# A transformer layer on eight cores: feed-forward rows centred only, the inverse deviation applied to the result, x turned in halves, one projection ahead of the first scores

**Profile.** How to read it: one execution, slowest core, us unless ns; L and a number is a source line. 1 busy time by engine, 2 the same in 40 slices (tenths; PEclk the granted TensorE clock), 3 DMA queues, 4 the chain that set the end, 5 groups by cost and what they waited for, 6 DMA issues and landing times.

```text
span 357.3 us, 6657 instructions; the slowest of 8 cores (355.4 to 357.3 us)
## 1 busy us (share of the span) xinstructions
PE 339.0 (95%) x2636; PEld 302.1 (85%) x2636; DVE 253.4 (71%) x400; ACT 207.9 (58%) x389; POOL 67.1 (19%) x82
## 2 busy tenths in 40 slices
PE   6787899999899999999999999999999999969996
PEld 6655688789898899899899899989989987758984
DVE  6999988557688378478658837837856868995623
ACT  3976743356778187367638728727755847733510
POOL 1600000002241032023013105103301412172000
PEclk9999999999999999999999999999999999989999
DMA  6950367945436735825653553573474425852103
GB/s 157 307 156 2 76 141 207 309 156 172 139 125 180 212 120 163 231 83 165 189 172 122 175 179 120 173 235 104 147 215 131 139 98 174 224 161 87 61 0 117
DMA packets 20543, 54.71 MB, mean 153 GB/s; under 512 B 6176, under 2 KB 7712, under 8 KB 20384
## 3 DMA queue, kind: packets, MB, share of 16 engines
q1 hardware_dynamic: 20512, 54.28, 50.2%
HBM read 51.13 MB, written 2.10 MB: 149 GB/s over the span
## 4 chain that ended last, share of the span: by engine, by line
PE 86%; DVE 10%; issue 1%; ACT 1%; DMA 1%; POOL 0%; DVEq 0%
PE acc L864 13%; PE acc L866 12%; PE acc L865 12%; PE proj L866 11%; PE proj L864 11%; PE proj L865 11%; PE score L970 4%; DVE lt L391 2%; PE pair L669 2%; PE turn L979 2%; PE res L655 2%; PE turn L864 1%; PE turn L866 1%; PE turn L865 1%; DVE wl L1191 1%
## 5 line engine op out<-in xcount | busy, mean ns | idle before, releaser
L1191 DVE TENSOR_TENSOR wl<-raw,wh 128x1024 fp32r<-128x1024 f32 x86 | 106.0, 1247 | 19.8 <-ACT wh L1055 18.9
L1055 ACT ACTIVATE wh<-raw 128x1024 fp32r<-128x1024 f32 x88 | 91.5, 1056 | 30.5 <-PE acc L866 27.7
L864 PE MATMUL proj<-xh,wh 128*128 128x256 f32 x336 | 97.2, 289 | 0.0
L866 PE MATMUL proj<-xh,wl 128*128 128x256 f32 x336 | 95.0, 283 | 0.0
L865 PE MATMUL proj<-xl,wh 128*128 128x256 f32 x336 | 94.9, 283 | 0.0
L865 PEld LDWEIGHTS proj<-xl,wh 128*128 128x128 f32 x336 | 64.3, 191 | 0.4
L864 PEld LDWEIGHTS proj<-xh,wh 128*128 128x128 f32 x336 | 64.3, 191 | 0.4
L866 PEld LDWEIGHTS proj<-xh,wl 128*128 128x128 f32 x336 | 64.2, 191 | 0.0
L1101 ACT ACTIVATE prob<-prob,stat 128x128 f32<-128x128 f32 x64 | 24.9, 391 | 54.0 <-DVE stat L1273 54.0
L827 POOL TENSOR_TENSOR rot<-rot,sinr 128x256 f32<-128x256 f32 x40 | 32.4, 810 | 114.2 <-ACT rot L1095 114.0
L864 PE MATMUL acc<-wh,oh 128*128 128x512 f32 x128 | 50.4, 394 | 0.0
(11 more groups left out here) (190 smaller groups left out, 489.4 us busy)
## 6 DMA issues: line engine op xcount, KB each, us to landing
raw<-in_stream SPq DMA_DIRECT2D x92, 512.0 KB, 5.0
qsc<-qsc SPq DMA_DIRECT2D x4, 256.0 KB, 4.1
h_rows<-hx SPq DMA_DIRECT2D x4, 256.0 KB, 3.5
h<-h_rows SPq DMA_DIRECT2D x4, 256.0 KB, 4.2
out<-h SPq DMA_DIRECT2D x3, 256.0 KB, 2.6
bias<-in_bias SPq DMA_DIRECT2D x1, 512.0 KB, 4.2
steps<-in_steps SPq DMA_DIRECT2D x1, 384.0 KB, 4.8
out<-h SPq DMA_DIRECT2D x2, 128.0 KB, 1.9
```

The source lines that it names most:

```text
L864: mm(out, wah, bh, start=start, stop=False)
L866: return mm(out, wal, bh, start=False, stop=stop)
L1055: nc.scalar.activation(dst, src, ACT.Copy).then_inc(done, 1)
L1191: v.tensor_tensor(dst, src, hi.bitcast(F32), ALU.subtract).then_inc(done, 1)
```

**Old kernel.**

| | before |
|---|---|
| median time, 3 runs | 360.49 us (360.41 to 377.78) |
| time of the profiled execution | 359.05 us |
| span of its slowest core | 357.3 us |
| span of the eight cores | 355.4 to 357.3 us |
| TensorE busy (matmuls) | 339.0 us, 95% |
| TensorE weight loads | 302.1 us, 85% |
| VectorE busy | 253.4 us, 71% |
| ScalarE busy | 207.9 us, 58% |
| GpSimd busy | 67.1 us, 19% |

**Task.**

```python
def _layernorm(x, axis=-1, eps=1e-05):
    m = jnp.mean(x, axis=axis, keepdims=True)
    v = jnp.var(x, axis=axis, keepdims=True)
    return (x - m) / jnp.sqrt(v + eps)

def _L0_ffn_ref(x, W, bias, A, Bf, coeffs, scales):
    out = jnp.einsum('bsd,od->bso', x, W) + bias
    xa = jnp.einsum('bsd,erd->ebsr', x, A)
    w = coeffs * scales
    upd = jnp.einsum('ebsr,eor,e->bso', xa, Bf, w)
    return out + upd

h = _L0_tok_ref(L0_tok_log_dt, x, L0_tok_B, L0_tok_inv_A_real, L0_tok_A_imag, 1024)
# attention: 32 query heads, 8 key heads of 128, rotary, causal, output projection wo
h = h + _L0_attn_ref(_layernorm(h, axis=-1), L0_attn_wq, L0_attn_wk, L0_attn_wv, L0_attn_wo)
h = h + _L0_ffn_ref(_layernorm(h, axis=-1), L0_ffn_W, L0_ffn_bias, L0_ffn_A, L0_ffn_Bf, L0_ffn_coeffs, L0_ffn_scales)
```

**Change tried.** The feed-forward input is `h - mean` alone. The residual add returns the sum of its result, half by half, and the mean is made from the two sums; ScalarE squares the centred rows with a sum; the inverse deviation, made from it, multiplies `acc` in the last operation. x is turned and split in four pieces, (block, half), and the first four chunks of W start on half 0. All splits are ScalarE's and VectorE's, and the bias is added by VectorE. Seven split buffers replace five, and the bias is loaded later. One projection of the next group runs ahead of the first scores. In the values' stage `turn_scales` runs one block later, and more splits run ahead of the statistics. Every `wh[:, slot, x]` becomes `wh[slot][:, x]` (not shown).

```diff
-NRAW, NSPLIT = 6, 5
+NRAW, NSPLIT = 6, 7
+BIAS_AT = 40
-POOL_LOW = (FFN_CHUNK + 1, FFN_CHUNK + 3)
...
+        def turn_order(b, i):
+
+            return BPC * i + b + 1
...
         def _(sp):
-            sp.wait_ge(h_in, 16 * NPC)
-            sp.dma_start(bias[:], ins["bias"]).then_inc(bias_in, 16)
             for i in range(NRAW, NCHUNKS):
 
+                if i == BIAS_AT:
+                    sp.dma_start(bias[:], ins["bias"]).then_inc(bias_in, 16)
                 split_done(sp, i - NRAW)
...
# GpSimd
-            for i in POOL_LOW:
-
-                pool.wait_ge(w_hi, i + 1)
-                g.tensor_tensor(wl[:, i % NSPLIT, :], raw[:, i % NRAW, :], wh[:, i % NSPLIT, :].bitcast(F32),
-                                ALU.subtract).then_inc(pool_lo, 1)
-            for b in range(BPC):
-
-                pool.wait_ge(bias_in, 16)
-                pool.wait_ge(xn_ready, 2 * b + 2)
-                g.tensor_tensor(h[:, b, :], h[:, b, :], bias[:], ALU.add).then_inc(hb_ready, 1)
...
# TensorE
-            def turn_x(n):
-                if n == 2:
+            def turn_x(b, i):
+                if b == 0:
                     pe.wait_ge(proj_free, JQ * NKV)
-                if n == 3:
+                else:
                     pe.wait_ge(score_free, BPC * NKV)
                     pe.wait_ge(o_lo, BPC * NKV)
-                for i in range(2):
-                    pe.wait_ge(xn_ready, 2 * (n - BPC) + i + 1)
...
+                pe.wait_ge(xn_ready, 2 * b + i + 1)
...
-                    if part == 1 and norm == 0:
-                        turn_scales()
                     for b in range(BPC):
+                        if norm == 0 and part == 1 and b == BPC - 1:
+                            turn_scales()
...
-                            pe.wait_ge(x_lo, 2 * (norm - BPC + b) + part + 1)
+                            pe.wait_ge(x_lo, turn_order(b, part))
                         order = [(half, j) for half in range(HALVES) for j in range(4)]
-                        if part == 0 and (b == BPC - 1 or norm == 0):
+                        if part == 0 or norm == 1:
 
                             order.sort(key=lambda hj: hj[1])
-                        for half, j in order:
-                            if part == 0 and b == 0 and (half, j) == turn_at:
-                                turn_x(norm + 1)
+                        for place, (half, j) in enumerate(order):
+                            if part == 0 and (b, place) in turns:
+                                turn_x(*turns[b, place])
...
-            for step in range(NKV):
+            project(JQ)
+            scores(0)
+            project(JQ + 1)
+            scores(1)
+            project(JQ + 2)
+            turn_probs(0)
+            project(JQ + 3)
+            attend(0)
+            project(JQ + 4)
+            turn_probs(1)
+            wo_units(0, [(0, 0), (1, 0)])
+            attend(1)
+            wo_units(0, [(2, 0), (0, 1), (1, 1), (2, 1), (3, 0), (3, 1)])
+
+            for step in range(1, NKV):
...
             wo_units(NKV - 1, [(2, 0), (3, 0)])
-            wo_units(NKV - 1, [(hq, 1) for hq in range(GQ - 1)])
-            turn_x(2)
-            wo_units(NKV - 1, [(GQ - 1, 1)])
-            token_major(ffn_chunk, 2, None, (1, 2))
+            wo_units(NKV - 1, [(hq, 1) for hq in range(GQ - 2)])
+            turn_x(0, 0)
+            wo_units(NKV - 1, [(hq, 1) for hq in range(GQ - 2, GQ)])
+            token_major(ffn_chunk, 1, None, {(0, 5): (1, 0), (1, 2): (0, 1), (1, 4): (1, 1)})
...
# ScalarE
+            def squares(b):
+
+                act.wait_ge(xn_ready, 2 * b + 2)
+                spare = prob[:].rearrange("q u h s -> q (u h s)") if b == 0 else qT[:, 0].rearrange("q h s -> q (h s)")
+                nc.scalar.activation(spare, xn[:, b, :], ACT.Square,
+                                     accum_out=square_sum[:, b:b + 1]).then_inc(squared, 1)
...
-            load_sqrt()
-            while n_split < FFN_CHUNK + 2:
-                split()
-            deviation(2)
             split()
             split()
-            x_high(2)
+            x_high(0, 0)
             split()
+            split()
+            x_high(1, 0)
+            split()
+            x_high(0, 1)
+            x_high(1, 1)
+            squares(0)
+            squares(1)
+            deviation(2)
             deviation(3)
-            x_high(3)
...
# VectorE
-            def normalise(n):
-                b = n % 2
-                r = rstd[:, b:b + 1]
-                inverse_deviation(n)
-                dve.wait_ge(inv_std, n + 1)
+            def centre(b):
+
+                dve.wait_ge(h_added, HALVES * (b + 1))
+                v.tensor_scalar(mean2[:, b:b + 1], h_sum[:, b, 0:1], h_sum[:, b, 1:2], 1.0 / D,
+                                ALU.add, ALU.mult).then_inc(mean_ready, 1)
+                dve.wait_ge(mean_ready, b + 1)
                 for i in range(2):
                     x = slice(i * BANK, (i + 1) * BANK)
-                    v.tensor_scalar(xn[:, b, x], h[:, b, x], mv[:, b, 0:1], r,
-                                    ALU.subtract, ALU.mult).then_inc(xn_ready, 1)
+                    v.tensor_scalar(xn[:, b, x], h[:, b, x], mean2[:, b:b + 1], None, ALU.subtract).then_inc(xn_ready, 1)
+
+            def variance(b):
+                dve.wait_ge(squared, b + 1)
+                v.tensor_scalar(rstd[:, b:b + 1], square_sum[:, b:b + 1], 1.0 / D, EPS,
+                                ALU.mult, ALU.add).then_inc(var_ready, 1)
...
-                    v.tensor_tensor(x, x, acc[:, b, half, :], ALU.add).then_inc(h_added, 1)
+                    v.scalar_tensor_tensor(x, x, 1.0, acc[:, b, half, :], ALU.mult, ALU.add,
+                                           accum_out=h_sum[:, b, half:half + 1]).then_inc(h_added, 1)
...
-                v.tensor_tensor(x, x, acc[:, b].rearrange("q z o -> q (z o)")[:, cols], ALU.add).then_inc(res_ready, 1)
+                v.scalar_tensor_tensor(x, acc[:, b].rearrange("q z o -> q (z o)")[:, cols], rstd[:, b:b + 1], x,
+                                       ALU.mult, ALU.add).then_inc(res_ready, 1)
...
             add_attention(0)
-            statistics(2)
-            normalise(2)
-            while n_split < FFN_CHUNK + 4:
-                split()
-            x_low(2)
+            centre(0)
+            split()
+            x_low(0, 0)
+            split()
             add_attention(1)
-            statistics(3)
-            normalise(3)
-            x_low(3)
+            centre(1)
+            split()
+            x_low(1, 0)
+            add_bias(0)
+            split()
+            x_low(0, 1)
+            x_low(1, 1)
+            split()
+            add_bias(1)
+            variance(0)
+            variance(1)
+            inverse_deviation(2)
+            inverse_deviation(3)
```

More of the change, by code:

```diff
@@ L77 @@
 RESULTS[-1:] = [(BPC - 1, slice(BANK + x.start, BANK + x.stop)) for x in LAST_PIECES]
-def w_lo_count(i):
-    return i + 1 - sum(j <= i for j in POOL_LOW)
 def kq_chunk(g):
@@ L715, in s4d, with transformer @@
     return emit
-def transformer(nc, ins, kept, ctx, out_dram):
+def transformer(nc, ins, kept, ctx, out_dram, h_dram):
     h, raw, raw_in, lora_w = kept.h, kept.raw, kept.raw_in, kept.lora_w
@@ L726, in sem @@
         return ctx.enter_context(nc.semaphore(name))
+    low_slots = [(sb(f"wh{i}", [P, D], F32R), sb(f"wl{i}", [P, D], F32R)) for i in range(EARLY_SPLITS, NSPLIT)]
     xn = sb("xn", [P, 2, D])
@@ L732, in transformer @@
     mv = sb("mv", [P, 2, 2])
+    h_sum, mean2, square_sum = sb("h_sum", [P, BPC, HALVES]), sb("mean2", [P, BPC]), sb("square_sum", [P, BPC])
     rstd = sb("rstd", [P, 2])
@@ L743, in transformer @@
     oh, ol = sb("oh", [P, 2, BPC, GQ * SEQ], F32R), sb("ol", [P, 2, BPC, GQ * SEQ], F32R)
-    sb("gap", [P, GAP])
-    wh, wl = sb("wh", [P, NSPLIT, D], F32R), sb("wl", [P, NSPLIT, D], F32R)
+    high = [(sb(f"wh{i}", [P, D], F32R), sb(f"wl{i}", [P, D], F32R)) for i in range(EARLY_SPLITS)]
+    wh, wl = zip(*(high + low_slots))
     xh, xl = sb("xh", [P, A8, TOK], F32R), sb("xl", [P, A8, TOK], F32R)
@@ L758, in transformer @@
     w_hi, w_lo = kept.w_hi, kept.w_lo
-    pool_lo, chunk_used = kept.pool_lo, sem("chunk_used")
+    chunk_used = sem("chunk_used")
     scale_turned, trig_ready = sem("scale_turned"), sem("trig_ready")
@@ L762, in transformer @@
         sem(x) for x in ("bn_step", "var_ready", "std_ready", "inv_std", "xn_ready"))
+    mean_ready, squared = sem("mean_ready"), sem("squared")
     x_turned, x_hi, x_lo = sem("x_turned"), sem("x_hi"), sem("x_lo")
@@ L777, in split_done, with turned_bank @@
         def split_done(pe, chunk):
[L778 to L785, removed]
+            pe.wait_ge(w_lo, chunk + 1)
+        def turned_bank(b, i):
+            if b == 0:
                 return proj_ps[:, i, :]
@@ L790, in tokens, with x_slice @@
             return slice(b * SEQ, (b + 1) * SEQ)
-        def x_slice(x, n, i):
-            return x[:, 4 * i:4 * i + 4, tokens(n % 2)]
```

(175 more changed lines are left out.)

21 lines of the change are left out of this document (10 added, 11 removed).

**Effect.** Run time went up by 3.4%.

The four timed executions of the changed kernel took 373.18, 373.32, 373.29 and 372.03 us, median 373.24 us. The kernel before took 360.41, 360.49, 376.70 and 377.78 us beside them. The reported ratio is 1.034, with a 95% interval of 1.030 to 1.039: slower, where 354.6 us had been forecast, and outside the range of 352.8 to 357.6 us. That ratio compares executions of the changed kernel in which all cores were held at a granted TensorE clock of 0.81 for part of the time with executions of the kernel before in which none was; without this the number can't be read.

The account below looks back on a forecast made before the run. TensorE was taken as the bound, busy 339.0 of 357.3 us. Gains of 1.5 + 1.3 + 1.9 + 1.5 = 6.2 us took 360.5 to 354.3 us; a few tenths of possible added cost made it 354.6 us, range 352.8 to 357.6 us.

Parts of the forecast that it names:

- Only its waits and its slow-clock stretches can be won.: Whole kernel: TensorE, busy 339.0 of 357.3 us, bounds it, so only its waits and slow-clock stretches can be won.
- The three waits, 4.7 us: TensorE waits 1.5 us at the first scores, 1.3 and 1.9 us at the turn of x; all were to vanish.
- The half-speed clock after the turn, 1.5 us: After the second wait at the turn of x, nine matmuls take 3.64 us, not about 2.1; 1.5 us won back.
- With GpSimd idle there both come down.: Before the feed-forward part: the normalising pair (2.83 us) and following split (3.33 us) shorten without GpSimd's two splits.
- The low part of the first half: At the turn of x: ready near 313.2 us, before remaining output-projection work ends near 314.4 us.
- The rival: VectorE's four added passes surface as waits, 361 us: Feed-forward chunks: VectorE's added splits and bias adds, 5 us, become waits, with 1.5 us slow clock; no separate chance given.

**Why the prediction was wrong.**

The forecast was 354.6 us; 373.24 us was measured. The waits it counted are gone as it said, but it took the full granted clock for given everywhere else, and that step failed. Slower by over 2% had been given a chance of 0.02.

**The main cause.** In the profiled execution of the changed kernel all eight cores ran for some 162 us, from about 59 us into the program, at a granted clock of 0.81. Cores go low in neighbouring pairs, four pairs to a chip; by mean clocks of about 0.91 and spans of about 370 us, at least three of the four pairs did so in each of the four timed executions. One such stretch costs about 18 us: in the changed kernel, cores without it take 351.8 us (median of 52 cores in a later timing, 351.2 to 354.5 us) and cores with it about 370.2 us; in the kernel before, 357.0 and 375.1 us. During it a core gets through 947 matmuls where another gets through 1,061 in the same 158 us. One low pair is enough, since the slowest core counts. Beside the changed kernel, the kernel before had executions free of it (360.41 and 360.49 us) and, to go by their times, others with it (376.70 and 377.78 us), and the ratio of 1.034 sets the free ones of before against the low ones of after.

**"Only its waits and its slow-clock stretches can be won."** This was the failed step, the claim that nothing but TensorE's waits and one short slow-clock stretch could move the time. It read a clock of 1.00 from 60 to 220 us in one profile as a property of the kernel. It was one draw: the kernel before itself is without a low pair in only 3 of 7 executions on one chip and 9 of 11 on another. The times of before held the sign, one run at 377.78 us between two at 360.4, and the forecast did not ask what made it. A change that moves how often that happens had no place in the sum or the range.

**What in the change moves it.** The clock falls in the first dense stretch, 512-column matmuls of the values' stage, before the feed-forward part or the early projection has run; so these are not what starts it. What differs there is that the weight stream starts at 50 to 53 us instead of 54 to 56 us, by core, and that three chunks are split ahead of the statistics instead of one. From 52 to 60 us, averaged over the eight cores of the profiled executions, ScalarE is busy 4.9 us instead of 3.2, and the DMA share is 0.85 instead of 0.59. With this stage put back and all else kept, 24 of 24 pairs stayed at the full level and the kernel took 355.19 us, while the changed kernel beside it had 6 of 32 pairs low and 372.01 us. Counted by executions with a low pair, kernels with early loads or early splits stand against kernels with the old stage at 6 of 8 against 2 of 17 on that chip, 14 of 14 against 8 of 12 on another, and 4 of 4 against 2 of 4 in the first timing. So the counts support that the new stage raises the chance. That it decides is refuted: put back on the second of these chips, the changed kernel still went low in 4 of 5 executions, and four cores fell in its profile under the old load (ScalarE 3.2 us, DMA share 0.57 from 52 to 60 us); and six of eight cores stayed at 1.00 in a later profile of the changed kernel under the new load (5.0 us, 0.80). The changed kernel itself ranges from 15 of 16 pairs to 6 of 32 from one timing to another. How much of the first timing is due to the change and how much to the chip and the time stays open, and so does what in the stage counts, if it is the load at all.

**The three waits, 4.7 us.** Right. All eight cores of the profile before have the 1.5 us at the first scores, and the 1.3 and 1.9 us (1.8 on some) at the turn of x before the feed-forward part; no core of the changed kernel has them. On one chip, at the full level, a core of the changed kernel with the old values' stage takes 352.05 us and one of the kernel before 357.1 us (medians of 48 and 82 cores), 5.0 us less; what the other 0.3 us is was not traced. Executions of the changed kernel itself without a low pair took 354.91 and 356.27 us.

**The half-speed clock after the turn, 1.5 us.** After the wait for the turned x, nine matmuls took 3.64 us instead of about 2.1. Right in kind and too large in the sum. It does not come back in the changed kernel, but in the profile before only cores 0 and 5 had it (granted clock 0.66 from 318 to 323 us, 1.00 on the other six); core 1 took 356.1 us without it. Taken from the one slowest core, it was added in full, so the sum was 6.2 us where 5.0 us were there per core. For whole executions without a low pair on that chip it is 5.4 us: 355.19 us with the old values' stage, against 360.56 us, the median of the nine of the kernel before.

**"With GpSimd idle there both come down."** This was said of the two VectorE operations per row block that make the input of the turn, and of the split behind them. Right. The pair went from 2.83 us (normalising) to 0.88 us (centring) and the split from 3.33 to 1.22 us. In the kernel before GpSimd was busy with its two splits and a bias add from 311.0 to 319.7 us, right across them; in the changed kernel it does nothing there. The low part of the first half came at 312.7 us where 313.2 had been expected. The add with a sum takes 0.69 us and 0.08 us to read the sum, a plain one 0.65 us.

**The rival: VectorE's four added passes surface as waits, 361 us.** It did not come: on the cores of the changed kernel at the full level, TensorE's longest wait from 62 us on, behind the first stage, is 0.3 us. The slower outcome had another source that no term of the forecast held.

**What to carry to other kernels.**

When timed executions of one kernel lie in two groups, find what separates them, core by core, before forecasting a change: here a step of 18 us stood in the data, over three times what the change wins. Count how often each kernel falls into the upper group and compare cores at the same granted clock, else a kernel that is 1.5% faster core for core (351.8 against 357.1 us) is reported as 3.4% slower. Where TensorE starts its first dense stretch with all cores at once, work that is not needed yet (a load or a split ahead of its time) may be worth leaving out, though that it brings the low level is not shown: here it bought 0.2 us, with a median of 351.8 us per core at the full level against 352.05 us with the old stage.

**What the runs showed of the hardware.**

- A granted clock of 0.81, which starts within 58 to 64 us of this program, among its first 512-column matmuls, and ends at 218 to 223 us in every profiled core that had it, while TensorE stayed busy. Its length, 159 to 163 us, was the same in the changed kernel, in its variants and in the kernel before with early loads. The Trainium skill, TensorE: Matmul & The Clock Gate, section "Seeing it yourself", has its peak-current limiter hold while the load lasts; if this is that limiter, these traces decide otherwise.
- It comes to two neighbouring cores together, and one pair of a die can have it without the other (cores 0 and 1 at 1.00 with 2 and 3 at 0.91 mean clock).
- At 0.81 a 512-column matmul is started every 0.26 to 0.27 us instead of 0.23, and the mixed work of this kernel loses 11% of its rate, not 19%.
- Two executions lay higher still: 394.37 us (splits put back, mean clock 0.81 to 0.84 on cores 0 to 3) and 396.63 us (kernel before, 0.81 on cores 4 and 5, 0.86 on 6 and 7). By their mean clocks these cores were low for longer than 162 us; when it began and ended was not seen.
- VectorE's 128x1024 split took 3.41 us while GpSimd worked on a split and a bias add, and 1.22 us in the changed kernel with GpSimd idle there. Not every operation slowed: two 128x512 `xl` splits beside the same bias add took 1.27 us together, and one in the changed kernel takes 0.69 us.
